# Joints of the last mixture reordered, and the first mixture's short tiles put between long ones

### What is the reference?

```python
x = x + L0_xattn(layernorm(x), ctx)          # 16 heads of 64, low-rank terms
x = x + L0_ffn(layernorm(x))                 # hidden 1024, silu, one shared expert beside the 8
x = x + L1_xattn(layernorm(x), ctx)          # 8 heads of 32
x = x + L1_ffn(layernorm(x))                 # hidden 256, gelu, no shared expert

def L1_ffn(x2):
    probs = softmax(x2 @ router_w)
    top_p, top_e = top_k(probs, 2)
    # for each token: sum over its two experts e of
    #   top_p * (gelu(x2 @ w_in[e] + b_in[e]) @ w_out[e] + b_out[e])
```

### Which lines change?

- First mixture: the last 7 long tiles and the 7 short ones alternate, long first. The table of tile experts, the slot rows, the loads and two semaphores follow this order.
- Ahead of the last mixture: ScalarE normalises 2 tiles in each of 5 steps, where it did 3, 2, 2, 3 in 4 steps. The transposes of a part wait for that part's tiles alone, and the third part goes behind the product of step `NT - 1`.
- Products of zeros: 8 at the end of the attention, 5 ahead of the last mixture's router product.
- The two tables of bias rows are loaded during the attention. The copy of the places stands ahead of the second activation of the first expert, no longer behind both. The second choices' columns are set in two halves.
- Two rest rounds stand ahead of the routed tiles, where there were 3, and 6 behind, where there were 5. The first two of the five parts of results are added in the last two of these rounds, and the other three behind.

```diff
@@ -939,11 +941,12 @@
             return
         step = make(1, 1)
         steps(pe, step, [(h + 1, NT - 5), (NT - 5, NT - 3), (NT - 3, NT - 1)])
-        ahead.transposes(pe, s_exp)
-        step(NT - 1, (NT - 1) % 2)
+        ahead.transposes(pe, (0, 1), s_exp)
+        step(NT - 1, (NT - 1) % 2, lambda: ahead.transposes(pe, (2,), s_exp))
         ahead.logits(pe, 0, s_xlo)
         step(NT, NT % 2)
         ahead.logits(pe, 1, s_xlo)
+        ahead.warm(pe, 8)
 
     def vector_parts(dve):
...
@@ -1157,8 +1160,8 @@
         if not ahead:
             steps(act, step, [(1, 3), (3, NT - 3), (NT - 3, NT - 1), (NT - 1, NT + 1)])
             return
-        steps(act, step, [(1, 3), (3, 11)])
-        for t in range(11, NT - 1):
+        steps(act, step, [(1, 3), (3, 9), (9, 10)])
+        for t in range(10, NT - 1):
             step(t, t % 2)
             ahead.normalise(act, *ahead.NORMALISED[t])
...
         self.base, W = nc.sbuf_base, DK * L.hid
         self.w1s, self.w2s = (ctx.enter_context(nc.sbuf_tensor(T + n, [P, 2, W], FP)) for n in ("w1s", "w2s"))
+        self.b1a, self.b2a = (ctx.enter_context(nc.sbuf_tensor(T + n, [P, E, d], FP)) for n, d in (("b1_rows", L.hid), ("b2_rows", D)))
+        self.kept = (nc.sbuf_base - self.base) // 4
...
@@ -1336,11 +1343,15 @@
         for e in range(2):
             sp.dma_start(self.w1s[:, e, :], self.w["w1"][e]).then_inc(self.s_w1d[e], 16)
             sp.dma_start(self.w2s[:, e, :], self.w["w2"][e]).then_inc(self.s_w2d[e], 16)
-
-    def transposes(self, pe, s_exp):
-
-        pe.wait_ge(self.s_xn, Last.RT)
-        for i, (to, t0, t1) in enumerate(self.parts):
+        for dst, name in ((self.b1a, "b1r"), (self.b2a, "b2r")):
+            src = self.w[name].rearrange("(a e) d -> a e d", a=1)
+            sp.dma_start(dst[:], src.to_broadcast(list(dst.shape))).then_inc(self.s_b, 16)
+
+    def transposes(self, pe, parts, s_exp):
+
+        for i in parts:
+            to, t0, t1 = self.parts[i]
+            pe.wait_ge(self.s_xn, t1)
             if i < 2:
                 pe.wait_ge(s_exp, NT - 1 + i)
             else:
@@ -1365,13 +1376,18 @@
                                              start=k == 0, stop=k == DK - 1)
         last.then_inc(self.s_lg, 1)
 
+    def warm(self, pe, times):
+
+        pe.wait_ge(self.s_xf, 3)
+        warm(self.nc, self.g, self.idle_ps, times)
+
     def scalar(self, act):
 
         for i, (ps, t0, t1) in enumerate(self.parts):
             act.wait_ge(self.s_t, i + 1)
             self.nc.scalar.copy(self.xf[:, :, t0 * P:t1 * P], ps).then_inc(self.s_xf, 1)
 
-    NORMALISED = {11: (0, 3), 12: (3, 5), 13: (5, 7), 14: (7, 10)}
+    NORMALISED = {10: (0, 2), 11: (2, 4), 12: (4, 6), 13: (6, 8), 14: (8, 10)}
 
     def normalise(self, act, t0, t1):
...
@@ -1435,7 +1451,7 @@
 
 
     CT = 4
-    REST, AHEAD = 2, 3
+    REST, AHEAD = 2, 2
     DT = CT + REST
...
                         self.load(sp, e)
                     sp.dma_start(b2d[:], self.w["b2d"]).then_inc(self.s_b, 16)
-                    for dst, name in ((self.b1a, "b1r"), (self.b2a, "b2r")):
-                        src = self.w[name].rearrange("(a e) d -> a e d", a=1)
-                        sp.dma_start(dst[:], src.to_broadcast(list(dst.shape))).then_inc(self.s_b, 16)
                     tokens = out.rearrange("(t p) d -> p t d", p=P)
...
@@ -1672,9 +1685,10 @@
                         for c in range(TOPK):
                             src = g.y[c * self.SECOND:c * self.SECOND + RT * P].rearrange("(t p) d -> p t d", p=P)
                             sp.dma_start(y[:, c, ts, :], src[:, ts, :]).then_inc(s_y[i], 16)
-                    sp.wait_ge(b_x, REST * E)
-                    sp.dma_start(tokens[:, RT:FULL, :], g.X[:, RT:FULL, :]).then_inc(s_out, 16)
                     for i in range(PARTS):
+                        if i == 2:
+                            sp.wait_ge(b_x, REST * E)
+                            sp.dma_start(tokens[:, RT:FULL, :], g.X[:, RT:FULL, :]).then_inc(s_out, 16)
                         ts = slice(i * each, (i + 1) * each)
                         sp.wait_ge(s_fin, i + 1)
...
                     pe.wait_ge(s_rl, 1)
+                    warm(nc, g, ps_h[:, 0, 0, 0:D], 5)
                     pe.wait_ge(s_xl, 3)
...
@@ -1873,6 +1889,9 @@
                         if 1 <= r and r + 1 < E:
                             self.high_w1(act, r + 1)
                         for m in range(M1):
+                            if r == 0 and m == 1:
+                                act.wait_ge(self.s_ct, 1)
+                                a_.copy(places[:], ps_c).then_inc(self.s_cc, 1)
                             act.wait_ge(s_m1, M1 * r + m + 1)
                             wait(act, s_hl, M1 * (r - 2) + m + 1)
                             a_.activation(hf[:, q, m, :], ps_h[:, q, m, :], L.func, bias=self.b1s[:, r, m:m + 1]).then_inc(s_h, 1)
@@ -1881,9 +1900,6 @@
                             a_.copy(hh[:, q, m, :], hf[:, q, m, :]).then_inc(s_hh, 1)
                         if r + 1 < E:
                             self.high_w2(act, r + 1)
-                        if r == 0:
-                            act.wait_ge(self.s_ct, 1)
-                            a_.copy(places[:], ps_c).then_inc(self.s_cc, 1)
                     act.wait_ge(s_wtt, 1)
                     a_.copy(wtt[:], ps_w).then_inc(s_wtt_sb, 1)
...
@@ -2051,7 +2067,9 @@
                             low_of_rest(r)
                         if r > AHEAD:
                             add_rest(r - 1)
-                    for i in range(PARTS):
+                        if E - 2 <= r < E:
+                            add_results(r - E + 2)
+                    for i in range(2, PARTS):
                         add_results(i)
 
...
@@ -2072,12 +2090,14 @@
                         i, t = divmod(k, RT)
                         if k == 0:
                             pool.wait_ge(self.s_k, 1)
-                        if k == RT:
-                            landed(pool, s_sc, RT)
-                            nc.gpsimd.iota(xn[:, 0:RT, TOKEN:GATE], pattern=[[P, RT], [1, 1]], base=self.SECOND, channel_multiplier=1,
-                                           allow_small_or_imprecise_dtypes=True).then_inc(s_gate, 1)
-                            nc.gpsimd.tensor_copy(xn[:, 0:RT, GATE:ROW], c.p2).then_inc(s_gate, 1)
-                            pool.wait_ge(s_gate, 2)
+                        if k in (RT, RT + 6):
+                            ts = slice(0, 6) if k == RT else slice(6, RT)
+                            for q in range(2):
+                                pool.wait_ge(s_sc[q], 16 * (3 if k == RT else 5))
+                            nc.gpsimd.iota(xn[:, ts, TOKEN:GATE], pattern=[[P, ts.stop - ts.start], [1, 1]], base=self.SECOND + P * ts.start,
+                                           channel_multiplier=1, allow_small_or_imprecise_dtypes=True).then_inc(s_gate, 1)
+                            nc.gpsimd.tensor_copy(xn[:, ts, GATE:ROW], c.p2[:, ts, :]).then_inc(s_gate, 1)
+                            pool.wait_ge(s_gate, 2 if k == RT else 4)
                         if k >= 2:
                             pool.wait_ge(s_sc[k % 2], 16 * (k // 2))
...
         link(dve, v.tensor_scalar(tile_e[:], tile_e[:], float(E - 1), None, ALU.min))
-        v.tensor_copy(m.eid[:, L.sh_tiles:L.tiles], tile_e[:, :, 0]).then_inc(self.s_eid, 1)
-        dve.wait_ge(self.s_eid, 1)
+        mixed, t0 = PAIRS - SINGLES, L.sh_tiles
+        t1 = t0 + mixed
+        v.tensor_copy(m.eid[:, t0:t1], tile_e[:, 0:mixed, 0]).then_inc(self.s_eid, 1)
+        for i, n in enumerate((mixed, PAIRS)):
+            v.tensor_copy(m.eid[:, t1:L.tiles].rearrange("p (n h) -> p n h", h=2)[:, :, i], tile_e[:, n:n + SINGLES, 0]).then_inc(self.s_eid, 1)
+        dve.wait_ge(self.s_eid, 3)
 
 
...
     unit = lambda j: j - (S - 1)
-    FIRST = S + PAIRS
-    rows_of = lambda j: 1 if isinstance(j, int) and j >= FIRST else ROWS
+    MIXED = S + PAIRS - SINGLES
+    single = lambda j: isinstance(j, int) and j > MIXED and (j - MIXED) % 2 == 1
+    rows_of = lambda j: 1 if single(j) else ROWS
 
...
         if single(j):
-            nc.scalar.copy(xf[:, q], ps_x[:, q, :, 0:P]).then_inc(s_xh, 1)
+            for k, made in enumerate((s_w1h, s_xh)):
+                nc.scalar.copy(xf[:, q, k], ps_x[:, q, k, 0:P]).then_inc(made, 1)
             return
         n = P * rows_of(j)
...
                         sp.wait_ge(half, 16 * TOPK * NT // 2)
-                if rows_of(j) == 1:
-                    r0 = PAIRS * ST + (j - FIRST) * P
+                if single(j):
+                    r0 = PAIRS * ST + (j - MIXED) // 2 * P
                     sp.dma_start(xin[:, q, 0, :], g.xs[r0:r0 + P, :]).then_inc(s_xl[q], 16)
                     if single(j - 2):
                         sp.wait_ge(s_m1, MP * (j - 1))
@@ -2503,7 +2528,7 @@
                     load_w1(e, unit(j), 1 - q)
                 else:
```

(36 more changed lines are left out.)

### What did one profiled run look like?

The page is one execution under the profiler, slowest core; times in us unless marked ns, Lnnn a source line. Parts: engine busy times, 40 slices in busy tenths (PEclk is TensorE's granted clock), DMA queues, the critical chain, the costliest instruction groups (busy, mean ns, idle before and its releaser), DMA issues. The chain is left out here.

```text
span 856.6 us, 17265 instructions
## 1 busy us (share of the span) xinstructions
PE 786.8 (92%) x5871; PEld 735.2 (86%) x5871; DVE 624.6 (73%) x1286; ACT 455.0 (53%) x989; POOL 262.4 (31%) x309
## 2 busy tenths in 40 slices
PE   8898999996979999999999999888899879989974
PEld 6887999996579999999999999866789868969874
DVE  3789999996684447878888875776788758756655
ACT  2643333323555566777777755642556636626652
POOL 4313323231015620233323533240324306433440
PEclk9999999998999999999999999996999979999998
DMA  8991000001303258666777758922010003633325
GB/s 234 332 272 39 2 0 1 1 1 24 136 21 140 92 169 308 231 216 215 214 230 245 234 141 279 324 31 99 1 50 2 2 13 113 226 118 111 112 95 177
DMA packets 59555, 112.44 MB, mean 131 GB/s; under 512 B 8610, under 2 KB 46596, under 8 KB 52964
## 3 DMA queue, kind: packets, MB, share of 16 engines
q1 hardware_dynamic: 47908, 94.00, 33.5%
q0 software_dynamic: 9408, 15.53, 7.5%
q10 hardware_dynamic: 2176, 2.10, 0.8%
HBM read 82.91 MB, written 28.70 MB: 130 GB/s over the span
## 5 line engine op out<-in xcount | busy, mean ns | idle before, releaser
L2473 POOL DMA_INDIRECT accumulated<-m_yo,m_token x39 | 77.6, 1989 | 187.2 <-ACT m_yo L2628 152.9
L143 PE MATMUL e_ps_o<-e_w2h,e_hh 128*128 128x256 f32 x440 | 122.6, 279 | 4.4 <-DVE e_hl L2674 4.3
L145 PE MATMUL e_ps_o<-e_w2h,e_hl 128*128 128x256 f32 x440 | 121.8, 277 | 0.0
L144 PE MATMUL e_ps_o<-e_w2l,e_hh 128*128 128x256 f32 x440 | 121.7, 277 | 0.0
L2608 ACT ACTIVATE e_hf<-e_ps_h,e_b1s 128x256 f32<-128x256 f32 (+1 forms) x248 | 98.0, 446 | 41.8 <-PE e_ps_h L145 28.9
L143 PE MATMUL e_ps_h<-e_xh,e_w1h 128*128 128x256 f32 x384 | 110.8, 288 | 5.6 <-issue 5.6
L1171 POOL TENSOR_TENSOR at_pr<-at_pr,at_inv 128x1168 f32<-128x1168 f32 (+2 forms) x48 | 58.8, 1238 | 173.4 <-DVE at_inv L987 173.4
L144 PE MATMUL e_ps_h<-e_xl,e_w1h 128*128 128x256 f32 x384 | 108.4, 282 | 0.0
L145 PE MATMUL e_ps_h<-e_xh,e_w1l 128*128 128x256 f32 x384 | 108.2, 282 | 0.0
L143 PEld LDWEIGHTS e_ps_o<-e_w2h,e_hh 128*128 128x128 f32 x440 | 82.6, 188 | 5.3 <-DVE e_hl L2674 5.3
L2674 DVE TENSOR_TENSOR e_hl<-e_hf,e_hh 128x512 fp32r<-128x512 f32 (+1 forms) x124 | 71.4, 625 | 18.8 <-ACT e_hh L2614 18.8
(11 more groups left out here) (443 smaller groups left out, 2223.9 us busy)
## 6 DMA issues: line engine op xcount, KB each, us to landing
e_w1s<-in_m_w SPq DMA_DIRECT2D x24, 1024.0 KB, 4.9
e_w2s<-in_m_w SPq DMA_DIRECT2D x24, 1024.0 KB, 7.3
slots_in<-zero SPq DMA_DIRECT2D x20, 258.0 KB, 8.9
e_xin<-slots_in SPq DMA_DIRECT2D x16, 258.0 KB, 4.8
last_slots_in<-zero SPq DMA_DIRECT2D x14, 258.0 KB, 8.7
d_xin<-last_slots_in SPq DMA_DIRECT2D x10, 258.0 KB, 2.8
d_results<-last_results SPq DMA_DIRECT2D x10, 256.0 KB, 5.4
as_wk<-in_a_wk SPq DMA_DIRECT2D x4, 512.0 KB, 8.9
```

Source lines behind the costliest of these rows:

```text
L143: nc.tensor.matmul(out, lh, rh, start=start, stop=False)
L144: nc.tensor.matmul(out, lh, rl, start=False, stop=False)
L145: return nc.tensor.matmul(out, ll, rh, start=False, stop=stop)
L2473: nc.gpsimd.indirect_dma_start(out=g.acc, out_offset=bass.IndirectOffsetOnAxis(ap=token[:, n, a:a + 1], axis=0), in_=yo[:, q, a, :], in_of ...
```

### How long did it take before?

| | |
|---|---|
| median of 3 runs | 857.92 us (855.84 to 860.13) |
| profiled execution, its own time | 858.36 us |
| its span in the trace | 856.6 us |
| busy TensorE / VectorE / ScalarE / GpSimd | 786.8 / 624.6 / 455.0 / 262.4 us |
| mean granted TensorE clock | 0.965 |
| moved by DMA | 112.44 MB, mean 131 GB/s |

### What was predicted before the run?

The prediction took four places on the path that sets the end: first mixture 8, attention's end 1.5, joint 2 and end adds 2.7 us. They sum to 14.2 us, from 857.9 to 843.7 us, range 837 to 850.

### What happened to the run time?

The edit saved 0.52% of the run time.

| | before | changed |
|---|---|---|
| median of 20 runs of each | 859.41 us (855.77 to 867.6) | 854.93 us (851.69 to 862.35) |
| ratio | | 0.9948, 95% interval 0.9927 to 0.9968 |
| profiled execution, its own time / span | 858.36 / 856.6 us | 855.54 / 853.7 us |
| mean granted clock of that execution | 0.965 | 0.972 |

The change takes off 4.5 us where 14.2 were predicted. The page of the changed kernel: its span, the busy time of each engine, and the granted clock in 40 slices.

What follows compares the result with a forecast made beforehand.

Steps and rivals of the forecast that it cites:

- the adds at the end: After the last round: five parts take 1.35 us each; moving two into the rounds takes 2.7 us off the end.
- the three other terms of the sum: First mixture 8 us, attention's end 1.5 us, and joint into the last mixture 2 us.
- The first mixture: End of first mixture: alternating tiles removes VectorE's 4.0 us wait and a 4.3 us scatter interval; 8.3, reduced to 8.
- each scatter has some ten microseconds more, so the backlog should be gone: First mixture: short tiles between long ones give scatters time, clearing the backlog before the last tile; counted as 8 us.
- The attention's end: TensorE empty 676 to 678 us: two tiles a step and waits per part give back some 1.5 of 2.0 us.
- the zero products: Joint into the last mixture: they keep TensorE's clock up, so two half-clock stretches give 2 us.
- keep the clock up across the joint: Joint into the last mixture: zero products hold full clock, where 698 to 700 us ran at 0.50; counted 2 us.
- The round that moved behind the tiles: Last mixture: the rest round moved behind the routed tiles costs there what it saves ahead of them.

### Why was the prediction right in direction and wrong in size?

**The main cause: the adds at the end.** The measured gain is 4.5 us, and the part of it that the traces show is 2.66 us: two of the five adds of routed results run between the last rounds, where VectorE has time, and no longer behind them. From the last round's add to the end of the span the trace shows 10.11 us before and 7.45 us after; with the adds alone put back behind the rounds it is 10.09 us again, and that kernel took 859.79 us, 0.9972 of the kernel before (0.9933 to 1.001). This term was predicted as 2.7 us, from the length of one add, and was right; the spread adds lengthen the last round by a quarter of a microsecond, which it left out. Of the three other terms of the sum, 11.5 of its 14.2 us, the times show no gain.

**The first mixture, predicted 8.3 us and counted as 8: about nothing.** The step that failed is "each scatter has some ten microseconds more, so the backlog should be gone". It took spacing between short tiles for relief of the queue. The backlog is a chain: GpSimd issues a tile's scatters only when those of the tile before have landed, and a long tile has two of them. Alternation changes the order of the tiles, not the number of scatters, and the landings took about as long as before (5.3 us in the median against 5.7, from 480 to 582 us). In the changed kernel GpSimd waits 45.6 us for landings between 500 and 582 us, before it waited 28.9; VectorE still waits 3.35 us for an older scatter before its last evacuation. With the old order put back alone the kernel took 855.38 us, 0.9929 of the kernel before, and the stretch from the first scatter to the reloaded tokens was 221.83 us against 221.40. The sum was also wrong to add VectorE's wait of 4.0 us to the scatter interval of 4.3: the last evacuation does start 4.42 us earlier after the change, but the last scatter only 2.20 (1.1 of them from before the first scatter), because it waits for the landing of the scatter ahead. What would shorten the stretch is fewer links: with 7 scatters left out it was 214.21 us, 7.2 less. With the late weight loads cut to 64 of 2048 columns it was 2.7 less, so the loads are only a part of it.

The Trainium skill, "DMA: Bandwidth & Descriptors", section "Rules for kernel authors", says that an accumulating DMA must wait for the earlier one's semaphore where both touch the same bytes, since an addition that lands in between is lost. This case's traces show what that rule costs when the tokens of successive tiles may be the same: waits of up to 9.61 us ahead of one scatter.

**The attention's end and the zero products, predicted 1.5 and 2 us: together nothing.** The gap that was to close did close: TensorE, empty from 676 to 678 us before, is fully busy there. But it then waits 1.05 us for VectorE (until 680.14), as in all seven traces of the changed kernel and its variants, and in six of them the clock fell within two microseconds of that wait. VectorE's work of the attention ended 14.56 us after the start of the last softmax before the change, with the clock at 1.00 as long as TensorE worked on it, and 14.57 after it. In the one changed form in which the clock stayed at 1.00 it was 13.18: 1.4 us less, close to the 1.5 predicted. So the step that failed is that the gain would stay: the fall of the clock took it back.

For the zero products the step that failed is that they "keep the clock up across the joint", the way from the last softmax of the attention to the first expert product of the last mixture. The clock had fallen ahead of them, to 0.50 from 680 to 682 us, after a stretch in which TensorE was busy 1.09 of 2 us. It was back at 1.00 from 684 to 686, and fell once more while the zero products ran: 0.67 from 686 and 0.50 from 688 to 690 us, with TensorE busy all the time. Before the change it was at 0.50 or 0.51 from 690 to 700, and TensorE was empty from 690 to 692. So the slow stretch moved ahead, and the 16 zero instructions ran in part in it: 5.39 us, where they took 3.70 in a trace with the clock at 1.00. They ended at 691.4, three microseconds after VectorE had finished the attention (688.33), and the last mixture could begin only then. What was hoped for behind them did come: the router's products ran at full clock and took 2.28 us instead of 3.78. But the first of them started 6.66 us after VectorE's end, where it was 4.82 before, and that took the 1.5 us back. The joint was 23.16 us before and 23.51 after. Without those 8 products it was 21.94 us, the router's products still took 2.28, and the kernel took 854.04 us. In the one trace with the products in which the clock did not fall at this place the joint was 20.42 us, and in two in which it stayed down for some ten microseconds 25.32: what the joint costs goes with the clock, and the zero products didn't keep it from falling.

**The round that moved behind the tiles, predicted neutral: right as far as the times show.** With it put back ahead the kernel took 857.59 us, 0.9946 of the kernel before, the same ratio as with it behind. In the profiled pair the last mixture up to its last rest round became 2.77 us longer (146.21 to 148.98 us); VectorE waited there up to 2.1 us for a slow landing of a scatter. The traces with two rounds ahead range from 146.09 to 150.15 us, the one with three has 146.97, so a cost of one or two microseconds isn't ruled out.

**What stays open.** Some 1.8 of the 4.5 us are not assigned to a place. In the profiled pair the second attention is 1.17 us shorter, but 1.14 of that lie ahead of its second softmax, before the steps that were changed. The bias rows, the earlier copy of the places, the halves of the second choices' columns and the 5 zero products ahead of the router were not put back alone. The time of a run goes with its mean granted clock: the changed kernel's 20 runs reach from 851.69 us at 0.974 to 862.35 us at 0.964, and a straight line through them falls by 6.4 us for each 0.01. In two other series the kernel before had median clocks of 0.960 and 0.964, and four forms of the changed kernel run beside it 0.964 to 0.968; the changed kernel had 0.972 in its own series. A difference of 0.003 would be enough for the 1.8 us. Compared at equal clock, with one line through all runs of a series and a level for each kernel, the four forms lie 1.5 to 2.8 us below the kernel before, each with a standard error of about 1 us, where their medians lie 3.3 to 7.1 below. In the second of these series the form with the adds behind and the one with three rounds ahead and the adds spread then differ by only 0.35 us; so the 2.66 us of the adds rest on the traces. Much of the clock is lost where nothing was changed: in the first 100 us the profiled run before lost 3.4 us of clock (the sum of 2 us times one less the granted clock over stretches of 2 us) and the changed one none. Whether the change raises the clock was not separated from this spread.

### What carries over to other kernels?

Work that one engine alone still has to do at the end is worth nearly its full length when it can go between the last rounds of another engine, and that length can be read off the rows in advance (here 2.7 us foretold, 2.66 measured at the end, a quarter of a microsecond paid in the last round). A wait ended by a DMA is first to be followed to what that DMA waited for: in this chain, where each transfer waits for the landing of the one before, fewer transfers helped most, faster landings some, and respacing the producers not at all. Filler products in front of a block's first real work cost what they end later than the other engines (here three microseconds), and the clock can fall while they run: the trace has to show that they pay.

### What did the runs show that had not been expected?

- The granted clock held at 1.00 through 2 us in which TensorE was empty (676 to 678 us, before), and in the changed kernel was 0.50 at 680 to 682 us after TensorE had been busy 2.00 and 1.09 us of the two stretches ahead. With about the same gap (busy 0.94 of 2 us) the trace with all adds behind stayed at 1.00. The gap alone doesn't tell whether the clock falls. It even fell to 0.50 at 688 to 690 us after 6 us in which TensorE was busy throughout.
- The same program thus differs by some 10 us from run to run (851.69 to 862.35 us), along with its mean clock. The Trainium skill, "TensorE: Matmul & The Clock Gate", section "What's actually happening", says that the number of slow products at the start of one kernel differs from run to run; the runs here agree in kind, with mean clocks of 0.962 to 0.977 for one program.
- Removing 97% of the bytes of the late weight loads (64 of 2048 columns stay) left landings still waited for, 15.7 us in five waits, and the median landing at 4.6 us against 5.3. Much of the landing time of these accumulating scatters is their own.
